# Softmax row sums moved from ScalarE to VectorE, token-shift copies from VectorE to ScalarE, and a new order of the middle passes

## The edit

ScalarE's `exp` no longer asks for row sums; VectorE's `p_rl` first sums the 512 exponentials of each row in four groups, then takes the reciprocal. Both copies that VectorE made for the token shifts are ScalarE's now. `ORDER` is another permutation of the same 754 steps; `FIRST_ORDER` and `FINAL_ORDER` stay as they are.

```diff
 ORDER = [
-    321, 0, 426, 318, 1, 427, 428, 2, 320, 3, 429, 5, 433, 430, 431, 4, 319, 322, 6, 323, 9, 7, 324, 437, 434,
+    426, 0, 428, 318, 427, 1, 429, 433, 2, 320, 5, 430, 3, 319, 322, 6, 4, 434, 431, 9, 437, 14, 10, 323, 7,
...
 ]
...
                         copy(hM[0:D // 2, :], pM[0:D // 2, 0, :]).then_inc(s_x_lo, 1)
+                    elif name == "shift_hi":
+                        act.wait_ge(s_turn_x, count.so_far("turn_x"))
+                        act.wait_ge(s_proj, count.so_far("proj"))
+                        act.wait_ge(s_proj_v, count.so_far("proj_v"))
+                        copy(hT[D // 2:D, 1:T], pQ[D // 2:D, 0, 0:T - 1]).then_inc(s_shift_hi, 1)
+                    elif name == "x_hi":
+                        act.wait_ge(s_x_turn, count.so_far("x_turn"))
+                        copy(hM[D // 2:D, 1:T], pM[D // 2:D, 0, 0:T - 1]).then_inc(s_x_hi, 1)
...
                             last = activation(probs[:, (n - 1) % 2, h, :], pS[:, (n - 1) % 2, h * P:(h + 1) * P], ACT.Exp,
-                                              bias=nmx[:, (n - 1) % 2, h:h + 1],
-                                              accum_out=sums[:, (n - 1) % 2, h:h + 1])
+                                              bias=nmx[:, (n - 1) % 2, h:h + 1])
...
-                    if name == "shift_hi":
-                        dve.wait_ge(s_turn_x, count.so_far("turn_x"))
-                        dve.wait_ge(s_proj, count.so_far("proj"))
-                        dve.wait_ge(s_proj_v, count.so_far("proj_v"))
-                        v.tensor_copy(hT[D // 2:D, 1:T],
-                                      pQ[D // 2:D, 0, 0:T - 1]).then_inc(s_shift_hi, 1)
-                    elif name == "x_hi":
-                        dve.wait_ge(s_x_turn, count.so_far("x_turn"))
-                        v.tensor_copy(hM[D // 2:D, 1:T],
-                                      pM[D // 2:D, 0, 0:T - 1]).then_inc(s_x_hi, 1)
-                    elif name == "ln_stats":
+                    if name == "ln_stats":
...
                         dve.wait_ge(s_exp, count.nth("exp", n))
                         dve.wait_ge(s_p_norm, count.nth("p_norm", n - 2))
+                        link(v.tensor_reduce(sums[:, (n - 1) % 2, :], probs[:, (n - 1) % 2, :, :], AX.X, ALU.add))
                         v.reciprocal(rl[:, (n - 1) % 2, :], sums[:, (n - 1) % 2, :]).then_inc(s_p_rl, 1)
```

More of the change, by code:

```diff
@@ L936, in section @@
                     act.sem_inc(s_shift_lo, count.rest("shift_lo"))
+                    act.sem_inc(s_shift_hi, count.rest("shift_hi"))
                     act.sem_inc(s_x_lo, count.rest("x_lo"))
+                    act.sem_inc(s_x_hi, count.rest("x_hi"))
                     act.sem_inc(s_ln_affine, count.rest("ln_affine"))
@@ L1127, in section @@
                     dve.drain()
-                    dve.sem_inc(s_shift_hi, count.rest("shift_hi"))
-                    dve.sem_inc(s_x_hi, count.rest("x_hi"))
                     dve.sem_inc(s_ln_stats, count.rest("ln_stats"))
```

## What the kernel has to compute

```python
x = x + _layernorm(_L0_attn_ref(_layernorm(x, axis=-1), ...), axis=-1)    # state-space layer
x = x + _layernorm(_L0_ffn_ref(_layernorm(x, axis=-1), ...), axis=-1)     # DEPTH = 2 layers:

def shift_token(t):                       # the upper 64 features come from the token before
    t1, t2 = jnp.split(t, 2, axis=-1)
    t2 = jnp.pad(t2, ((0, 0), (1, 0), (0, 0)))[:, :-1]
    return jnp.concatenate([t1, t2], axis=-1)

def _layer(x, ...):
    h = shift_token(x)
    q, k, v = jnp.split(h @ wqkv, 3, axis=-1)
    q, k = rotary_xpos(l2norm(q) * qs, l2norm(k) * ksc)
    x = x + local_attention(q, k, v) @ wo # 8 heads of 64, window 64: masked softmax(q k^T) v
    h = shift_token(x)
    h = layernorm(h) * lg + lb
    a, g = jnp.split(h @ w1 + b1, 2, axis=-1)
    return x + (a * gelu(g)) @ w2 + b2
```

## The kernel as it stood

| what | before |
|---|---|
| time, median of 3 runs (lowest to highest) | 1688.78 us (1687.7 to 1689.86) |
| profiled execution, its span | 1688.45 us, 1686.6 us |
| busy share: TensorE, ScalarE, VectorE, GpSimd | 90%, 74%, 69%, 67% |
| chain that ended last: TensorE, VectorE, ScalarE | 67%, 12%, 9% |
| TensorE's waits between 300 and 1500 us, the largest: for ScalarE's copy of the shifted `hM`; for VectorE's `uT`; for VectorE's `rs`; for ScalarE's exponentials `probs` | 8.0; 6.6; 6.2; 6.1 us |

### Profiler output for the unedited kernel

The page is one execution under the profiler, slowest core; times in us unless marked ns, Lnnn a source line. Parts: engine busy times, 40 slices in busy tenths (PEclk is TensorE's granted clock), DMA queues, the critical chain, the costliest instruction groups (busy, mean ns, idle before and its releaser), DMA issues.

```text
span 1686.6 us, 43115 instructions
## 1 busy us (share of the span) xinstructions
PE 1515.4 (90%) x14993; PEld 1034.9 (61%) x14993; DVE 1168.5 (69%) x2901; ACT 1246.7 (74%) x3735; POOL 1133.8 (67%) x1124
## 2 busy tenths in 40 slices
PE   3589988999999999999999999999998999989995
PEld 2356655666666666676666666676665756666563
DVE  3566876667776777767777687766787677765663
ACT  1277777977788677886788777896778867877782
POOL 0686776657776597657885577775877569755671
PEclk9999999999999999999999999999999999999998
DMA  4010101101010101101011011100101010110110
GB/s 118 22 27 13 27 20 33 24 14 29 20 37 21 26 20 27 36 11 26 20 36 33 14 23 23 42 21 23 24 20 42 11 27 20 33 29 13 23 30 14
DMA packets 41759, 45.26 MB, mean 27 GB/s; under 512 B 7586, under 2 KB 26572, under 8 KB 41548
## 3 DMA queue, kind: packets, MB, share of 16 engines
q1 hardware_dynamic: 41548, 42.49, 10.6%
HBM read 8.92 MB, written 4.19 MB: 8 GB/s over the span
## 4 chain that ended last, share of the span: by engine, by line
PE 67%; DVE 12%; ACT 9%; issue 7%; POOL 4%; DMA 0%; SPq 0%; PEldq 0%; DVEq 0%; PEld 0%; ACTq 0%; POOLq 0%
PE pQ L670 11%; PE pO L778 7%; PE pQ L678 6%; PE pS L758 6%; PE pO L785 5%; PE pT L765 5%; PE pM L657 5%; ACT probs L920 4%; PE pM L644 4%; PE pM L651 4%; PE pQ L696 3%; PE pS L748 2%; PE pQ L687 2%; DVE rs L1057 2%; DVE rot L1056 2%
## 5 line engine op out<-in xcount | busy, mean ns | idle before, releaser
L1240 POOL TENSOR_TENSOR probs<-probs,rl 128x512 f32<-128x512 f32 x256 | 266.1, 1041 | 235.7 <-DVE rl L1114 235.0
L1235 POOL TENSOR_TENSOR rot<-rot,rs 128x512 f32<-128x512 f32 x256 | 325.4, 1275 | 113.2 <-DVE rs L1057 113.2
L920 ACT ACTIVATE probs<-pS,nmx 128x128 f32<-128x128 f32 x1024 | 362.1, 377 | 19.5 <-DVE nmx L1109 18.6
L1249 POOL TENSOR_TENSOR rot<-rot,rnorm 128x512 f32<-128x512 f32 x256 | 264.7, 1042 | 42.4 <-ACT rnorm L878 40.1
L670 PE MATMUL pQ<-wqkv_s,hT 128*128 128x512 f32 x512 | 267.0, 621 | 12.1 <-ACT qT L830 4.9
L1056 DVE TENSOR_TENSOR rot<-pQ,tab_c 128x512 f32<-128x512 f32 x256 | 175.5, 685 | 70.0 <-ACT sq L872 68.8
L1109 DVE TENSOR_REDUCE nmx<-pS 128x4 f32<-128x512 f32 x256 | 171.8, 684 | 74.5 <-PE pS L758 73.6
L920 ACT ACTIVATION_READ_ACCUMULATOR probs<-pS,nmx 128x1 f32 x1024 | 222.3, 217 | 0.0
L872 ACT ACTIVATE sq<-pQ 128x512 f32<-128x512 f32 x256 | 154.1, 603 | 80.9 <-PE pQ L670 78.2
L830 ACT ACTIVATE probsT<-pT 128x512 f32<-128x512 f32 x256 | 153.9, 601 | 39.7 <-PE pT L765 33.1
L1057 DVE TENSOR_TENSOR rs<-pQ,tab_s 128x512 f32<-128x512 f32 x256 | 174.3, 681 | 0.0
(11 more groups left out here) (132 smaller groups left out, 2954.1 us busy)
## 6 DMA issues: line engine op xcount, KB each, us to landing
v_even<-v_odd SPq DMA_DIRECT2D x224, 128.0 KB, 2.2
xin<-in_L_attn_x_dram SPq DMA_DIRECT2D x17, 256.0 KB, 2.9
out_dram<-outb SPq DMA_DIRECT2D x16, 256.0 KB, 2.6
wqkv_s<-in_L_ffn_wqkv_dram SPq DMA_DIRECT2D x2, 768.0 KB
cst<-const_dram SPq DMA_DIRECT2D x1, 960.0 KB, 4.6
w_s<-in_L_ffn_w_dram SPq DMA_DIRECT2D x2, 341.0 KB
wo_s<-in_L_ffn_wo_dram SPq DMA_DIRECT2D x2, 256.0 KB
w_s<-in_L_ffn_w_dram SPq DMA_DIRECT2D x4, 64.0 KB
```

The costliest lines, as they stand in the source:

```text
L920: last = activation(probs[:, (n - 1) % 2, h, :], pS[:, (n - 1) % 2, h * P:(h + 1) * P], ACT.Exp, bias=nmx[:, (n - 1) % 2, h:h + 1], accum_ ...
L1235: g.tensor_tensor(rot[:, slot, a, :], rot[:, slot, a, :], rs[:, slot, a, :], ALU.add).then_inc(s_rope_add, 1)
L1240: g.tensor_tensor(pair, pair, rl[:, (n - 1) % 2, :].unsqueeze(2).to_broadcast([P, 4, P]), ALU.mult).then_inc(s_p_norm, 1)
L1249: g.tensor_tensor(x, x, scale, ALU.mult).then_inc(s_qk_scale, 1)
```

## Timing with the edit

About level: a run takes 0.35% more time than it did.

The changed kernel takes 1695.64 us (median of 6 runs, 1693.96 to 1696.14) beside 1689.2 us for the kernel before in the same session (1687.7 to 1689.98). The ratio is 1.0035, with an interval from 1.0025 to 1.0046: slower by about 6 us. The profiled execution took 1693.96 us, its span is 1692.2 us.

A forecast was written before the change was run, and what follows sets the result against it. TensorE sets the pace, busy 188.0 of 200 us in the middle, so only its waiting can change: 8 to 12 us back of 73, against perhaps 2 to 5 us lost at the ends, gives 1682 us, between 1660 and 1705.

The forecast's parts named there:

- a cost of 2 to 5 us at the ends: First and last passes, order kept: longer softmaxes and shift halves in line on ScalarE cost perhaps 2 to 5 us.
- 8 to 12 us back in the middle: Middle passes: new order and freer ScalarE return 8 to 12 us of TensorE's 73 us of waiting.
- Heads were to follow each other at 0.25 us: ScalarE's exponentials: without the accumulator read, the next head starts after an estimated 0.25 us instead of 0.34.
- The row sums were to add 155 to 175 us: VectorE: 256 sums of 512 elements, each between half of 1207 ns and 684 ns, add 155 to 175 us.
- VectorE was to gain about 120 us: VectorE's load: sums added, 64 copies removed (44 us), about 120 us more work, 15 us per pass.
- ScalarE was to lose about 65: ScalarE's load: some 100 us saved over 256 softmax steps, less 38 us of shift copies, about 65 us net.
- The way from the start of the exponentials to the reciprocal: Score to probability: exponentials end 0.4 us earlier, a sum of about 0.65 us follows, each softmax some 0.3 us longer.
- the 0.4 that the prediction reckoned: ScalarE: a softmax step without accumulator reads saves about 0.4 us.
- ScalarE's relief: Middle passes: a freer ScalarE should shorten TensorE's waits for its copies and exponentials, within 8 to 12 us back.
- nearly half of its 73 us of waiting: TensorE between 300 and 1500 us: waits for ScalarE's copies and exponentials make up nearly half of about 73 us.
- can hide: Middle passes: the new order can hide the longer softmax and the shift halves following each other; no separate size given.
- The strongest way to the other side: VectorE at four fifths delays rotations, gates, residuals; TensorE waits 15 to 20 us more, 1704 us; slower overall 0.37.

## Looking back

### Why the prediction was wrong

**The main cause.** The kernel got slower because the row sums and the shift copies were moved in the first and last pass too, whose order was kept, and cost more there than the six middle passes, whose order was laid anew, gave back. With the old division put back in the first and last pass only, the kernel took 1687.14 us, 0.11% under the kernel before instead of 0.35% over it. In the traces the two ends lost 9.9 us (2.9 in the first pass, 7.0 in the tail, the last 150 to 160 us) and the stretch between gained 4.3; by the medians, with the old division at the ends, the gain that is left is 0.8 us, between 0.3 and 3.5. The prediction had the signs of both right and both sizes wrong: a cost of 2 to 5 us at the ends, 8 to 12 us back in the middle, hence 1682 us, faster. The measured 1695.64 us lies inside its range of 1660 to 1705 us, on the other side of the kernel before; the range held it because it was 45 us wide, not because the sum was right. That an order laid anew would take the cost away at the ends too is likely from the middle passes, but no run tried it.

**The moved work was sized well on VectorE, too high on ScalarE.** Heads were to follow each other at 0.25 us instead of 0.34 on ScalarE without the accumulator reads, and their median spacing in the trace is 0.25 us; four now take 1.14 us together. The row sums were to add 155 to 175 us on VectorE and added 173.7. VectorE was to gain about 120 us in all and gained 113.0 (1168.5 to 1281.5); ScalarE was to lose about 65 and lost 48.5 (1246.7 to 1198.2). The way from the start of the exponentials to the reciprocal was to grow by about 0.3 us. The exponentials got 0.27 us shorter (1.41 to 1.14), and the sum with its reciprocal takes 0.89 us in VectorE where the reciprocal alone took 0.18, so by these durations it grew by about 0.44 us; a softmax saves ScalarE 0.27 us and not the 0.4 that the prediction reckoned.

**The step that failed first: the cost of the ends was mis-sized, 2 to 5 us for 9.9.** I counted the longer way of a softmax, and not what an inserted instruction does to everything behind it in a queue that is walked in a fixed order. VectorE early in the tail, before the change:

```profile
1537.85 0.38 DVE L1000 BATCH_NORM_AGGREGATE mv<-stats 128x2 f32<-128x6 f32 x4
1538.15 0.15 DVE L1114 RECIPROCAL rl<-sums 128x4 f32<-128x4 f32 x1
1538.21 1.09 DVE L1011 TENSOR_SCALAR outb<-xres,mv,rstd 128x128 f32<-128x128 f32 x4
1539.33 0.69 DVE L1015 TENSOR_TENSOR outb<-x,outb 128x512 f32<-128x512 f32 x1
1539.94 0.68 DVE L1109 TENSOR_REDUCE nmx<-pS 128x4 f32<-128x512 f32 x1
1540.54 1.36 DVE L1011 TENSOR_SCALAR hn<-pM,mv,rstd 128x128 f32<-128x128 f32 x4
```

and the same steps after:

```profile
1537.36 0.38 DVE L999 BATCH_NORM_AGGREGATE mv<-stats 128x2 f32<-128x6 f32 x4
1537.65 0.65 DVE L1113 TENSOR_REDUCE sums<-probs 128x4 f32<-128x512 f32 x1
1538.34 0.18 DVE L1114 RECIPROCAL rl<-sums 128x4 f32<-128x4 f32 x1
1538.43 1.83 DVE L1010 TENSOR_SCALAR outb<-xres,mv,rstd 128x128 f32<-128x128 f32 x4
1540.30 0.69 DVE L1014 TENSOR_TENSOR outb<-x,outb 128x512 f32<-128x512 f32 x1
...
1541.51 1.36 DVE L1010 TENSOR_SCALAR hn<-pM,mv,rstd 128x128 f32<-128x128 f32 x4
```

The normalized `hn` starts 2.69 us after the `mv` before it and 4.15 us after it now, and TensorE stands waiting for it. Its transposes of `hn` before:

```profile
1541.96 0.66 PE L637 MATMUL pM<-cst,hn 128*128 128x128 f32 x4 [0.33 <-DVE hn L1011]
```

and after:

```profile
1542.93 0.55 PE L637 MATMUL pM<-cst,hn 128*128 128x128 f32 x3 [2.03 <-DVE hn L1010]
```

They waited 0.33 us there before the change and 2.03 us after. The sum takes 0.65 us of the 1.46; about as much, 0.74, was lost because the `outb` instructions behind it now ran beside GpSimd's scaling of the probabilities (more on that at the end). So a sum of 0.65 us held up an MLP that had nothing to do with that softmax for twice its length. TensorE's granted clock added to it in this execution: it was 0.58 from 1543 to 1547 us, a part of that time at the lower of its two levels (1.2 GHz), and 1.00 over the same steps before; the MLP's matmuls right behind `hn` took 2.08 us instead of 1.13, and some 1.1 us of the tail's 7.0 went there. With the shift copies alone put back at the ends TensorE waited the same 2.03 us and the clock stayed at 1.00, so that fall does not come with the wait each time. Over the whole tail TensorE's waits for the scaled probabilities grew too. Its waits from 1531 us on, before:

```profile
PE pM L637 <- DVE hn L1011: 4.8, 2, 4.5
...
PE pT L765 <- POOL probs L1240: 1.0, 2, 0.7
```

and after:

```profile
PE pM L637 <- DVE hn L1010: 7.0, 3, 4.7
PE pT L765 <- POOL probs L1238: 3.4, 5, 1.0
```

With the row sums alone put back at the ends these two waits of the tail were 4.8 and 1.6 us; with the shift copies alone put back they were 6.9 and 2.5. So it is the sums that lengthen them.

The other half of the loss is the two halves of a shift, which stand in line on ScalarE at 0.59 us each. With the row sums put back at the ends they still cost 4.4 us there in the trace; with the shifts put back the row sums cost 5.5. I had priced both together at no more than one of them.

**The step that failed second: ScalarE's relief did not shorten TensorE's waiting in the middle.** I took TensorE's waits for ScalarE for nearly half of its 73 us of waiting between 300 and 1500 us, and expected a freer ScalarE to give some of them back. In two middle passes of 397.85 us before and 396.23 after, TensorE is not busy for 24.1 and 24.5 us, which is no less. Added up between 300 and 1500 us, its waits for ScalarE rose from 32.8 to 47.1 us, and those for VectorE, which had got the work, fell from 24.3 to 17.8. The wait that was largest before, for the shifted `hM`, even grew. TensorE's waits between 300 and 1500 us, before:

```profile
PE pM L632 <- ACT hM L830: 8.0, 6, 1.5
PE pM L651 <- DVE uT L1037: 6.6, 6, 1.1
```

after:

```profile
PE pM L632 <- ACT hM L830: 20.6, 12, 2.7
...
PE pM L651 <- DVE uT L1036: 1.8, 6, 0.3
```

Most of that growth belongs to the new order: with the old division under the new order this wait was 16.3 us in the same stretch. Waits for VectorE's gates (`uT`) went down in exchange. The 0.8 us that a middle pass gains appear as 1.0 us less busy time of TensorE for the same matmuls (373.76 to 371.75 us in two passes). What in the new order brings that was not tried, and why the waits for ScalarE grew although it was freer stays open beyond the order.

**What I left out: order and division are one thing.** I treated the new order as something that "can hide" a cost of a few us. With the two lists exchanged, the new division under the old order took 1753.38 us and the old division under the new order 1725.38 us, 65 and 37 us over the kernel before. Each pairing of a division with its own order is within 1 us per pass of the other, and each wrong pairing costs 5.5 to 9.5 us per pass. More than three quarters of the larger loss come with the row sums: moved alone, under the old order, they gave 1739.07 us. The first and last pass are pairings of the new division with an order not laid for it, and the page before already showed that the first is not slack: from its third slice of 42 us on, TensorE was busy eight to nine tenths of the time.

**The strongest way to the other side, as I had put it,** was a VectorE at four fifths that delays rotations, gates and residuals in the middle, at 1704 us. VectorE did reach four fifths (161.0 of 200 us), and the middle passes still got shorter under their new order. Delay in VectorE's longer queue is real, as the 1739.07 us with the sums under the old order show, but in the changed kernel it made about half of what the ends lost, on `hn` and on the scaled probabilities. That the time came out slower is no merit of this rival: it stood for the middle passes.

**The granted clock is not the cause.** Its mean over the run was 0.986 in the profile of the changed kernel and 0.992 before. Changed executions at 0.986 and 0.992 took 1693.96 and 1694.05 us, those at 0.983 and 0.984 took 1695.48 to 1696.14; the kernel before took 1687.58 us at 0.985. So the clock can account for some 2 of the 6 us, not for the rest.

### What to carry to other kernels

When engines walk a fixed interleaving, an instruction moved from one queue to another can cost more than its own duration, by what stands behind it in the new queue. Lay the order anew in every stretch that runs the moved work (not tried here for the two ends), or keep the old division where the order is kept (1687.14 us here instead of 1695.64). Price a kept order as a stretch of its own, and ask of each inserted instruction which unrelated step comes next in that queue and who waits for it. Two copies that two engines made side by side become a chain when one engine makes both, whatever that does for the other engine's load.

### What the runs showed of the hardware

VectorE's `tensor_scalar` from SBUF to SBUF can stand still while GpSimd works. The four `outb` instructions in a middle pass, timeline of VectorE before:

```profile
880.21 3.50 DVE L1011 TENSOR_SCALAR outb<-xres,mv,rstd 128x128 f32<-128x128 f32 x4
```

and GpSimd at the same time:

```profile
880.10 1.27 POOL L1235 TENSOR_TENSOR rot<-rot,rs 128x512 f32<-128x512 f32 x1
881.33 2.04 POOL L1249 TENSOR_TENSOR rot<-rot,rnorm 128x512 f32<-128x512 f32 x2
```

After the change the same four come where GpSimd is idle:

```profile
885.49 1.12 DVE L1010 TENSOR_SCALAR outb<-xres,mv,rstd 128x128 f32<-128x128 f32 x4 [3.00 <-POOL rstd L1196]
```

They take 3.50 us beside GpSimd's work on 512 columns and 1.12 us without it. Three of the four are slow there, at 1.08 to 1.25 us, and each of these ends 0.08 to 0.09 us after one of GpSimd's instructions ends; the fourth takes 0.34. GpSimd's instructions on 4 columns do not slow them: beside one of these of 1.04 us the four took 1.09 us in the tail before. In the tail it went the other way: the four took 1.09 us before and 1.83 after, when the later row sum had pushed them under GpSimd's scaling of the probabilities. The Trainium skill, GPSIMD Engine Reference, in the section Specifications, says that GpSimd shares its SBUF interfaces with VectorE and contends with VectorE instructions in a two-port mode or with two SBUF inputs. The trace agrees that the two contend; in which mode this `tensor_scalar` runs it does not show, and the threefold duration is this case's number. What part of the 0.8 us per middle pass comes from moving these four away from GpSimd's work was not tried.

The second finding is the accumulator read of ScalarE: it shows 217 ns in the groups before the change, but taking it away shortened four heads by only 0.27 us together (1.41 to 1.14): a read of 0.20 us began 0.25 us into an exponential of 0.36, and the next exponential began 0.09 us later.
